# A two-layer vision-tower kernel: casting the high parts of the next pair's Q and K on ScalarE

## The chip, the core and the metric

The kernel runs on one core of a Trainium2 chip. The core has five engines that run their own instruction streams and meet at semaphores: TensorE (PE: matrix products and transposes), VectorE (DVE), ScalarE (ACT), GpSimd (POOL) and SyncE (SP), which issues most of the copies (DMA). The metric is the time of one execution on the device in microseconds; the kernel before took 1499.48 us as the median of three runs (1499.28 to 1503.58).

## The reference

Two transformer layers over 2 batches of 1024 tokens of 256 features. The first layer is a causal convolution over tokens, attention of 16 heads with rotary positions and a causal mask, and a mixture of 8 experts with one expert a token. The second is linear attention and a gated feed-forward layer. The change is in the first layer's attention:

```python
x = _layernorm(h)
q = jnp.einsum('bsd,hdk->bshk', x, W_Q) + b_Q
k = jnp.einsum('bsd,hdk->bshk', x, W_K) + b_K
v = jnp.einsum('bsd,hdk->bshk', x, W_V) + b_V
q = _apply_rotary(q, sin, cos)
k = _apply_rotary(k, sin, cos)
scores = jnp.einsum('bqhd,bkhd->bhqk', q, k) / ATTN_SCALE   # causal mask follows
z = jnp.einsum('bhqk,bkhd->bqhd', softmax(scores), v)
h = h + jnp.einsum('bqhd,hdm->bqm', z, W_O) + b_O
```

## The kernel before

The attention takes the 16 heads in 8 pairs. Products are made in fp16 with each operand split in a high part (the number rounded to fp16) and a low part (what the rounding left), so that a product is nearly as exact as in fp32. For one pair the work is:

- **Projection of Q and K** in eight blocks of 512 tokens, m = 0 to 7: Q for even m, K for odd, m = 0 to 3 for batch 0 and 4 to 7 for batch 1 (`project_qk`, TensorE). ScalarE adds the bias (`evac_qk`, tile `qf`). VectorE swaps the rotary partners (`swap`). GpSimd multiplies by cosine and sine (`q_cos`, `q_swap` in `rotate`). VectorE adds the two (`rotated`, tile `q_rot`). Then the high part `hi` is cast from `q_rot`, and the low part `lo_q` or `lo_k` is `q_rot` less `hi`. Both of these last steps are GpSimd's in the kernel before (lines 729 and 733). For the first pair alone, ahead of the loop, VectorE makes the low parts.
- **Spreading.** SyncE waits for the high and low parts of a batch and issues twelve copies that lay them out as matrix operands (`spread`: `Q2`, `K2`, `Qz` and `Kz`; `Kz` lies in the storage of the tile `XN`, and so the rows call it).
- **Row maxima.** TensorE computes all causal score tiles once in 36 pieces (`tile_scores`, line 1683), VectorE takes their maxima (line 1241), and the maxima give one shift for each row block, which is copied into `Qz`.
- **Steps.** 24 steps a pair: TensorE makes shifted scores (`scores`), ScalarE exponentiates (`exps`, tile `P`) and casts the high part of the result (`high`, `PT_hi`), VectorE makes the low part (`low`, `PT_lo`), TensorE multiplies by V two steps later (`times_V`). At the ends of sums ScalarE divides (`divide`, tile `z`).

Each engine's order is written out by hand. The table `BESIDE` says what further pieces stand beside each of the 24 steps: among them the projections of the next pair, in steps 0, 2, 3, 5, 7, 8, 10 and 12, its V blocks in steps 8, 9, 21 and 23, and its row maxima from step 11 on, the first of which need the copies of batch 0. On ScalarE step s consists of the exponential of step s + 1, the first two pieces beside it, the high part of step s, the third piece, and a division where a sum has ended. On VectorE the swap of m stands in m's own step and the sum `q_rot` two steps later; it waits for the low part of m - 1, and ScalarE's bias for m waits for it in turn, as two buffers are used in turn. On GpSimd the rotary terms of m come ahead of the high and low part of m - 1. SyncE's order in a pair is: the weights of the next pair, the shift of batch 1, the output weights, the copies of batch 0, those of batch 1, the next shift. The loop over pairs runs the body with the next pair prepared seven times (called turns here); the eighth pair prepares none.

Of the kernel before, what the change touches and what calls it, by code (L numbers as in the profile page):

```python
# [66 lines left out]
def build(nc, ins, where, out):  # L67
    f32, f16, bf16 = mybir.dt.float32, mybir.dt.float16, mybir.dt.bfloat16
    ALU, ACT, AX = mybir.AluOpType, mybir.ActivationFunctionType, mybir.AxisListType
    ctx = ExitStack()  # L70
    with ctx:
# [47 lines left out]
        with ExitStack() as st:  # L119
# [13 lines left out]
            q_rot = sb("q_rot", [128, 2, 512], stack=st)  # L133
            hi = sb("hi", [128, 2, N], f16, st)
# [155 lines left out]
        qk_rotated = sem("qk_rotated")  # L290
        qk_hi_ready = sem("qk_hi_ready")
# [121 lines left out]
        NS = len(STEPS)  # L413
# [3 lines left out]
        NQK, NV, NM = 8, 4, 36  # L417
# [29 lines left out]
        def beside(first, last):  # L447

            table, flat = [], []
            for s in range(NS):  # L450
                row = [u for u in BESIDE[s] if not (first and u[1] < 0) and not (last and u[1] > 0)]
                table.append(row)
                flat += row
            if last:
                table.append(AFTER)
                flat += AFTER
            whole = [u for row in BESIDE for u in row]
            before = [(k, d - 1, m) for k, d, m in whole[-2:]] if not first else [("max", 0, 22), ("max", 0, 23)]
            parity = 1 if first and (len(flat) - len(whole)) % 2 else 0
            out, i = [], 0  # L460
            for row in table:
                out.append([])
                for u in row:
                    prior = before[i] if i < 2 else flat[i - 2]
                    out[-1].append((u, 6 + (i + parity) % 2, prior))
                    i += 1
            return out
# [44 lines left out]
        def alone(eng):  # L512

            eng.sem_inc(passed[eng.engine], 1)
# [152 lines left out]
        def _(pool):  # L667
# [42 lines left out]
            def rotate(hp, first=False):  # L710

                for m in range(NQK + 1):
                    if m < NQK:
                        t0 = (m // 2) % 2 * 512
                        pool.wait_ge(qk_biased, NQK * hp + m + 1)
                        if not isinstance(hp, int) or NQK * hp + m > 0:
                            pool.wait_ge(qk_rotated, NQK * hp + m)
                        last = nc.gpsimd.tensor_tensor(q_cos[:, m % 2, :], qf[:, m % 2, :], rope[:, 0, t0:t0 + 512], ALU.mult)  # L718
                        if not first:
                            pool.wait_ge(partners_swapped, NQK * hp + m + 1)  # L720
                            last = nc.gpsimd.tensor_tensor(q_swap[:, m % 2, :], q_swap[:, m % 2, :], rope[:, 1, t0:t0 + 512], ALU.mult)  # L721
                        last.then_inc(rope_terms_ready, 1)
                    if m >= 1:
                        k = m - 1
                        part = hi[:, k % 2, k // 2 * 512:k // 2 * 512 + 512]
                        dst = lo_q if k % 2 == 0 else lo_k
                        pool.wait_ge(qk_rotated, NQK * hp + k + 2)
                        alone(pool)
                        nc.gpsimd.tensor_scalar(part, q_rot[:, k % 2, :], 1.0, 0.0, ALU.mult, ALU.add).then_inc(qk_hi_ready, 1)  # L729
                        if first:  # L730
                            continue
                        pool.wait_ge(qk_hi_ready, NQK * hp + k + 1)
                        nc.gpsimd.tensor_tensor(dst[:, k // 2 * 512:k // 2 * 512 + 512], q_rot[:, k % 2, :], part, ALU.subtract).then_inc(qk_lo_ready, 1)

            permute(0)
# [93 lines left out]
        def _(act):  # L829
# [69 lines left out]
            def evac_qk(hp, m, b):  # L899
                act.wait_ge(qk_projected, NQK * hp + m + 2)  # L900

                if not isinstance(hp, int) or NQK * hp + m > 1:
# [3 lines left out]
                nc.scalar.activation(qf[:, m % 2, :], bank(b), ACT.Identity,  # L906
                                     bias=b_in[:, m % 2, bass.ds(hp, 1)]).then_inc(qk_biased, 1)

            def evac_v(hp, par, m, b):
                act.wait_ge(v_projected, NV * hp + m + 2)  # L910
                nc.scalar.activation(V_hi[:, par, 4 * m:4 * m + 4, :, 0:64], bank(b).rearrange("p (t h d) -> p t h d", t=4, h=2), ACT.Copy).then_inc(v_hi_ready, 1)
# [49 lines left out]

            def pair(hp, par, first, last):
                units = beside(first, last)
                for s in range(NS):
                    if s + 1 < NS:
                        exps(hp, s + 1, first)
                    elif not last:
                        exps(hp + 1, 0, False)
                    evac_beside(hp, par, units[s][:2])
                    high(hp, s, first)  # L970
                    evac_beside(hp, par, units[s][2:])
                    for n, e in enumerate(ENDS):
                        if e + 3 == s:
                            divide(hp, n, first)
                        elif e + 3 == s + NS and not first:
                            divide(hp - 1, n, False)
                if last:
                    divide(hp, 7, False)
                    evac_beside(hp, par, units[NS])
# [1091 lines left out]
```

## Time and profile before

| what | value |
| --- | --- |
| median of 3 runs | 1499.48 us (1499.28 to 1503.58) |
| the profiled execution | 1496.75 us |
| its span | 1494.9 us, granted TensorE clock 0.894 of full speed |
| busy: TensorE / VectorE / ScalarE / GpSimd | 1131.3 / 1015.0 / 687.8 / 540.6 us |
| chain that ended last | issue 30%, VectorE 23%, TensorE 23%, GpSimd 7%, SyncE's queue 5%, ScalarE 4%, DMA 3% |
| attention stage | about 130 to 760 us of the span |

The profile is of one execution. The span runs from the first to the last instruction; the execution's own time is 1.85 us longer. The chain follows the work that ended last back from the end: its shares say where time passed on that one path, and "issue" is time in which an engine waited for nothing that the profile shows. Busy shares are means over stages with different limits, so a stage is read by its own rows.

### The profile page before, as it was taken

Reading aid. Unit: us, or ns where it says so; the run is one execution under the profiler, and the core shown is the slowest. Engines: PE = TensorE matmul, PEld = TensorE weight load, DVE = VectorE, ACT = ScalarE, POOL = GpSimd, SP = SyncE. Lnnn points to the kernel's source line nnn. Section 1 sums busy time; section 2 is a strip of 40 time slices with the busy share of each in tenths; the row PEclk is TensorE's granted clock in tenths of the full one; section 3 lists DMA queues with packets and bytes.
Section 4 is the critical chain, followed back from the end, with each engine's and each line's share of the span. In section 5 each row is a group of like instructions: output and inputs, shape, how many; then the busy total and the mean of one; then the engine's idle time right before and its main releaser. Section 6 shows DMA issues by size and latency. Waiting matters only on the chain.

```text
span 1494.9 us, 34114 instructions
## 1 busy us (share of the span) xinstructions
PE 1131.3 (76%) x11474; PEld 793.9 (53%) x11475; DVE 1015.0 (68%) x2172; ACT 687.8 (46%) x1386; POOL 540.6 (36%) x597
## 2 busy tenths in 40 slices
PE   5866788787787877788887506999946999974855
PEld 5732465565555555555565305777734666642433
DVE  6888878777687876888775361111126888867997
ACT  2431656665566655656567522333312433343332
POOL 7242836547173562736500050000043233203331
PEclk9976989999999999999999857999977999987577
DMA  4523120302203022220300753010030000000000
GB/s 146 191 54 78 47 54 5 82 17 47 56 22 70 11 53 51 47 54 5 76 12 2 227 199 110 29 35 32 29 95 12 0 0 0 1 1 8 14 14 22
DMA packets 72006, 75.02 MB, mean 50 GB/s; under 512 B 34916, under 2 KB 53479, under 8 KB 71751
## 3 DMA queue, kind: packets, MB, share of 16 engines
q1 hardware_dynamic: 69240, 66.16, 16.3%
q0 software_dynamic: 2640, 7.21, 1.4%
q8 instruction: 75, 1.23, 0.4%
q14 instruction: 51, 0.42, 0.1%
HBM read 37.89 MB, written 10.22 MB: 32 GB/s over the span
## 4 chain that ended last, share of the span: by engine, by line
issue 30%; DVE 23%; PE 23%; POOL 7%; DVEq 5%; SPq 5%; ACT 4%; DMA 3%; POOLq 0%; ACTq 0%
DVE row_max L1241 5%; DVE PT_lo L1255 4%; PE banks L1724 3%; PE banks L1683 3%; PE banks L1740 2%; PE banks L1931 2%; DVE Lr L1557 2%; PE banks L1648 2%; PE banks L1706 2%; PE banks L1707 2%; POOL sorted_x L752 2%; POOL hi L729 1%; DVE AT_lo L1464 1%; PE banks L1657 1%; ACT AT_hi L1061 1%
## 5 line engine op out<-in xcount | busy, mean ns | idle before, releaser
L1241 DVE TENSOR_REDUCE row_max<-banks 128x4 f32<-128x512 f32 x288 | 190.7, 683 | 81.3 <-PE banks L1683 59.0
L1255 DVE TENSOR_TENSOR PT_lo<-P,PT_hi 128x1024 f16<-128x1024 f32 (+1 forms) x192 | 222.9, 1164 | 3.4 <-ACT PT_hi L927 3.2
L919 ACT ACTIVATE P<-banks 128x1024 f32<-128x1024 f32 (+1 forms) x192 | 156.0, 813 | 142.1 <-DVE PT_lo L1255 120.1
L1683 PE MATMUL banks<-K,Q 128*128 128x256 f16 (+3 forms) x480 | 127.1, 315 | 90.2 <-DMA XN<-lo_k 41.5
L927 ACT ACTIVATE PT_hi<-P 128x1024 f16<-128x1024 f32 (+1 forms) x192 | 161.1, 839 | 0.3 <-PE banks L1724 0.2
L1706 PE MATMUL banks<-Q,K 128*128 128x512 f16 (+3 forms) x384 | 130.1, 339 | 4.4 <-DMA Qz<-shift 3.2
L1724 PE MATMUL banks<-V_hi,PT_hi 128*128 128x65 f16 x1152 | 128.9, 197 | 4.4 <-DVE PT_lo L1255 4.4
L1724 PE MATMUL banks<-V_lo,PT_hi 128*128 128x64 f16 x1152 | 128.8, 195 | 0.0
L1724 PE MATMUL banks<-V_hi,PT_lo 128*128 128x65 f16 x1152 | 128.4, 196 | 0.0
L1707 PE MATMUL banks<-Qz,XN 128*128 128x512 f16 (+3 forms) x384 | 126.9, 338 | 0.0
L1683 PEld LDWEIGHTS banks<-K,Q 128*128 128x128 f16 x480 | 47.5, 102 | 137.6 <-DVE row_max L1241 64.9
L1724 PEld LDWEIGHTS banks<-V_hi,PT_hi 128*128 128x128 f16 x1152 | 109.7, 100 | 14.3 <-DVE PT_lo L1255 6.0
L1648 PE MATMUL banks<-xnT,w_qk 128*128 128x512 f16 x384 | 102.2, 409 | 16.9 <-issue 7.8
L718 POOL TENSOR_TENSOR q_cos<-qf,rope 128x512 f32<-128x512 f32 x64 | 88.8, 1388 | 70.8 <-ACT qf L906 70.8
L1724 PEld LDWEIGHTS banks<-V_lo,PT_hi 128*128 128x128 f16 x1152 | 108.7, 101 | 5.9 <-issue 1.1
L1724 PEld LDWEIGHTS banks<-V_hi,PT_lo 128*128 128x128 f16 x1152 | 108.7, 99 | 0.0
L791 POOL TENSOR_SCALAR qz<-qkT,cst 128x256 f32<-128x256 f32 x128 | 59.1, 482 | 126.1 <-DVE qkT L1448 126.1
L1860 PE MATMUL banks<-W,xnT 128*128 x368 | 85.5, 385 | 12.3 <-issue 12.0
L721 POOL TENSOR_TENSOR q_swap<-q_swap,rope 128x512 f32<-128x512 f32 x56 | 82.0, 1464 | 26.8 <-DVE q_swap L1208 26.8
L1860 PEld LDWEIGHTS banks<-W,xnT 128*128 128x128 f32 x368 | 68.0, 190 | 26.0 <-issue 17.7
L729 POOL TENSOR_SCALAR hi<-q_rot 128x512 f16<-128x512 f32 x64 | 63.6, 994 | 49.5 <-DVE q_rot L1214 49.5
L906 ACT ACTIVATE qf<-banks,b_in 128x512 f32<-128x512 f32 x64 | 43.9, 685 | 74.0 <-PE banks L1648 49.2
(276 smaller groups left out, 2995.3 us busy)
## 6 DMA issues: line engine op xcount, KB each, us to landing
W<-in_L_ffn_W SPq DMA_DIRECT2D x16, 1024.0 KB, 12.6
x_in<-in_x SPq DMA_DIRECT2D x16, 512.0 KB, 3.9
K<-hi SPq DMA_DIRECT2D x64, 128.0 KB, 2.4
Q<-hi SPq DMA_DIRECT2D x32, 128.0 KB, 2.3
Q<-lo_q SPq DMA_DIRECT2D x32, 128.0 KB, 2.3
Qz<-hi SPq DMA_DIRECT2D x32, 128.0 KB, 2.4
XN<-lo_k SPq DMA_DIRECT2D x32, 128.0 KB, 2.4
sorted_x<-zeros POOLq DMA_DIRECT2D x23, 128.0 KB, 4.2
```

Of the source, the lines that this page charges most:

```text
L718: last = nc.gpsimd.tensor_tensor(q_cos[:, m % 2, :], qf[:, m % 2, :], rope[:, 0, t0:t0 + 512], ALU.mult)
L721: last = nc.gpsimd.tensor_tensor(q_swap[:, m % 2, :], q_swap[:, m % 2, :], rope[:, 1, t0:t0 + 512], ALU.mult)
L919: nc.scalar.activation(P[:, s % 3, 0:w], bank(2 * (s % 2), 2)[:, 0:w], ACT.Exp).then_inc(probs_ready, 1)
L927: nc.scalar.activation(PT_hi[:, s % 3, 0:w], P[:, s % 3, 0:w], ACT.Copy).then_inc(PT_hi_ready, 1)
L1241: nc.vector.tensor_reduce(row_max[:, h, 4 * u:4 * u + 4], bank(at).rearrange("p (c t) -> p c t", c=4), AX.X, ALU.max).then_inc(row_max_rea ...
L1255: nc.vector.tensor_tensor(PT_lo[:, s % 3, 0:w], P[:, s % 3, 0:w], PT_hi[:, s % 3, 0:w], ALU.subtract).then_inc(PT_lo_ready, 1)
L1648: last = nc.tensor.matmul(bank(b), w_qk16[:, k, m % 2, c, :], x[:, c, m // 2 * 512:m // 2 * 512 + 512], start=(c == 0 and k == 0 and x is ...
L1683: last = nc.tensor.matmul(dst, Q2[:, par, h, b * T + q * 128:b * T + (q + 1) * 128], K2[:, par, h, b * T + ks[0] * 128:b * T + (ks[-1] + 1 ...
L1706: nc.tensor.matmul(dst, K2[:, par, h, keys], Q2[:, par, h, queries], start=True, stop=False)
L1707: last = nc.tensor.matmul(dst, Kz[:, par, h, keys], Qz[:, par, h, queries], start=False, stop=True)
L1724: last = nc.tensor.matmul(bank(4 + n % 2)[:, c:c + wide], X[:, s % 3, cols], V[:, par, 8 * b + k, h, 0:wide], start=first, stop=True, skip ...
L1860: nc.tensor.matmul(bank(6 + u)[:, 0:256], gelT[:, u, f, :], W2[:, bass.ds(e, 1), f, :].rearrange("p a f -> p (a f)"), start=(f == 0), stop ...
```

## The change

In the turns that prepare a next pair, the cast of the high part leaves GpSimd. A new function of ScalarE, `high_qk`, waits for the sum `q_rot` and casts it with an activation into the same tile, counting the same semaphore. It stands three steps behind the step that projects the block, as the last piece of that step ahead of a division: for m = 0 to 7 in steps 3, 5, 6, 8, 10, 11, 13 and 15. GpSimd's low part now waits for that semaphore from ScalarE; what it does and its place behind the rotary terms of the following block are as before. The preparation of the first pair, ahead of the loop, still casts on GpSimd.

```diff
                         dst = lo_q if k % 2 == 0 else lo_k
-                        pool.wait_ge(qk_rotated, NQK * hp + k + 2)
-                        alone(pool)
-                        nc.gpsimd.tensor_scalar(part, q_rot[:, k % 2, :], 1.0, 0.0, ALU.mult, ALU.add).then_inc(qk_hi_ready, 1)
                         if first:
+                            pool.wait_ge(qk_rotated, NQK * hp + k + 2)
+                            alone(pool)
+                            nc.gpsimd.tensor_scalar(part, q_rot[:, k % 2, :], 1.0, 0.0, ALU.mult, ALU.add).then_inc(qk_hi_ready, 1)
                             continue
                         pool.wait_ge(qk_hi_ready, NQK * hp + k + 1)
+                        alone(pool)
                         nc.gpsimd.tensor_tensor(dst[:, k // 2 * 512:k // 2 * 512 + 512], q_rot[:, k % 2, :], part, ALU.subtract).then_inc(qk_lo_ready, 1)
...
+            def high_qk(hp, m):
+                act.wait_ge(qk_rotated, NQK * hp + m + 2)
+                alone(act)
+                nc.scalar.activation(hi[:, m % 2, m // 2 * 512:m // 2 * 512 + 512], q_rot[:, m % 2, :], ACT.Copy).then_inc(qk_hi_ready, 1)
...
             def pair(hp, par, first, last):
                 units = beside(first, last)
+                steps = [s for s in range(NS) for u in BESIDE[s] if u[0] == "qk"]
                 for s in range(NS):
...
                     high(hp, s, first)
                     evac_beside(hp, par, units[s][2:])
+                    if not last and s - 3 in steps:
+                        high_qk(hp + 1, steps.index(s - 3))
```

What moves is shown by two places of the engines' orders. ScalarE in step 8 before (`P` the exponential, `qf` the bias of m = 5, `PT_hi` the high part of step 8, `V_hi` the first V block, then step 9's exponential):

```order
L919 ACTIVATE P<-banks 128x1024
L900 REGISTER_ALU
L906 ACTIVATE qf<-banks,b_in 128x512
L927 ACTIVATE PT_hi<-P 128x1024
L910 REGISTER_ALU
L911 ACTIVATE V_hi<-banks 128x8x64
L914 REGISTER_ALU
L919 ACTIVATE P<-banks 128x896
```

and the same step after:

```order
L925 ACTIVATE P<-banks 128x1024
L901 REGISTER_ALU
L907 ACTIVATE qf<-banks,b_in 128x512
L933 ACTIVATE PT_hi<-P 128x1024
L916 REGISTER_ALU
L917 ACTIVATE V_hi<-banks 128x8x64
L913 ACTIVATE hi<-q_rot 128x512
L920 REGISTER_ALU
L925 ACTIVATE P<-banks 128x896
```

The cast of m = 3 has come in between the V block and the exponential of the next step; nothing else has changed its place.

GpSimd before, for the rotary terms of m = 4 and the split of m = 3:

```order
L715 REGISTER_ALU
L718 TENSOR_TENSOR q_cos<-qf,rope 128x512
L721 TENSOR_TENSOR q_swap<-q_swap,rope 128x512
L729 TENSOR_SCALAR hi<-q_rot 128x512
L733 TENSOR_TENSOR lo_k<-q_rot,hi 128x512
```

and after:

```order
L715 REGISTER_ALU
L718 TENSOR_TENSOR q_cos<-qf,rope 128x512
L721 TENSOR_TENSOR q_swap<-q_swap,rope 128x512
L734 TENSOR_TENSOR lo_k<-q_rot,hi 128x512
```

The cast is gone from GpSimd's order and the low part stands directly behind the sine terms.

## Rows read from the trace of the kernel before

**Rows 1.** Chain of waits, turn 3 (start us, us, engine, tile, line).

```profile
350.02 1.17 POOL lo_k L733
...
351.28 0.55 SPq L568
...
359.35 2.33 DMA XN<-lo_k
...
365.19 1.39 PE banks L1648 x6
```

**Rows 2.** TensorE's timeline, turns 2, 3; windows (us, busy, granted clock, DMA share, GB/s).

```profile
274.97 0.23 PE L1683 MATMUL banks<-K,Q 128*128 128x128 f16 x1 [2.54 <-DMA XN<-lo_k]
...
276.76 1.46 PE L1648 MATMUL banks<-xnT,w_qk 128*128 128x512 f16 x6
...
361.73 0.23 PE L1683 MATMUL banks<-K,Q 128*128 128x128 f16 x1 [3.75 <-DMA XN<-lo_k]
...
268.00:282.00 14.00, 10.95 (x153) 1.00 0.36 83
...
355.00:368.00 13.00, 9.25 (x101) 0.87 0.35 82
```

**Rows 3.** Who waited for whom (us in total, times, longest).

```profile
PE banks L1683 <- DMA XN<-lo_k: 41.5, 8, 15.2
```

**Rows 4.** Lines of ScalarE, 130 to 750 us (busy, mean ns, idle before).

```profile
L919 ACT ACTIVATE P<-banks 128x896 f32<-128x896 f32 (+2 forms) x165 | 133.9, 812 | 128.4 <-DVE PT_lo L1255 108.2 <-issue 13.6 <-PE banks L1709 6.0
```

**Rows 5.** Lines of GpSimd, 130 to 750 us.

```profile
L729 POOL TENSOR_SCALAR hi<-q_rot 128x512 f16<-128x512 f32 x56 | 56.8, 1014 | 38.1 <-DVE q_rot L1214 38.1
```

**Rows 6.** GpSimd's timeline, turn 3.

```profile
332.34 1.16 POOL L733 TENSOR_TENSOR lo_q<-q_rot,hi 128x512 f16<-128x512 f32 x1
...
349.02 0.92 POOL L729 TENSOR_SCALAR hi<-q_rot 128x512 f16<-128x512 f32 x1
...
371.04 0.61 POOL L729 TENSOR_SCALAR hi<-q_rot 128x512 f16<-128x512 f32 x1
```

**Rows 7.** ScalarE's timeline, turn 3.

```profile
338.02 1.05 ACT L927 ACTIVATE PT_hi<-P 128x1024 f16<-128x1024 f32 x1
338.96 0.48 ACT L919 ACTIVATE P<-banks 128x384 f32<-128x384 f32 x1
...
342.43 0.93 ACT L937 ACTIVATE z<-banks,inv_sum 128x64 f32<-128x64 f32 x4 [2.14 <-DVE inv_sum L1260]
...
351.48 0.60 ACT L911 ACTIVATE V_hi<-banks 128x512 f16<-128x512 f32 x1 [0.46 <-PE banks L1657]
351.98 0.91 ACT L919 ACTIVATE P<-banks 128x896 f32<-128x896 f32 x1
```

**Rows 8.** ScalarE's and GpSimd's timelines, turns 1, 2 and 7.

```profile
175.55 0.91 ACT L919 ACTIVATE P<-banks 128x896 f32<-128x896 f32 x1
...
175.17 1.16 POOL L733 TENSOR_TENSOR lo_k<-q_rot,hi 128x512 f16<-128x512 f32 x1
...
266.42 0.91 ACT L919 ACTIVATE P<-banks 128x896 f32<-128x896 f32 x1
...
263.13 1.46 POOL L733 TENSOR_TENSOR lo_k<-q_rot,hi 128x512 f16<-128x512 f32 x1
...
713.90 0.91 ACT L919 ACTIVATE P<-banks 128x896 f32<-128x896 f32 x1
...
710.50 1.15 POOL L733 TENSOR_TENSOR lo_k<-q_rot,hi 128x512 f16<-128x512 f32 x1
```

**Rows 9.** VectorE's timeline, turn 3.

```profile
329.63 2.15 DVE L1255 TENSOR_TENSOR PT_lo<-P,PT_hi 128x896 f16<-128x896 f32 x1
...
339.27 1.01 DVE L1214 TENSOR_TENSOR q_rot<-q_swap,q_cos 128x512 f32<-128x512 f32 x1
340.20 1.27 DVE L1241 TENSOR_REDUCE row_max<-banks 128x4 f32<-128x512 f32 x2
...
389.11 1.08 DVE L1255 TENSOR_TENSOR PT_lo<-P,PT_hi 128x896 f16<-128x896 f32 x1
```

## The prediction

> **What bounds the kernel now.** The change lies in the attention stage alone, so I read that stage. Its pair loop has seven turns that prepare a next pair (turn 1 around 137 to 225 us, turn 3 around 314 to 402 us, turn 7 around 675 to 750 us); the eighth prepares none and is untouched. I took the chain of waits in turn 3 first, to see what ends last there; then who waited for whom, to see whether all turns do the same; then the timelines of ScalarE, GpSimd and VectorE around the place that the chain names.
>
> The chain says this. GpSimd finishes the low part of the fourth projection (m = 3, K of the first batch) at 350.02 + 1.17 = 351.19; SyncE at once begins its twelve copies of batch 0 at 351.28; the last is issued at 359.35 and has landed 2.33 later; TensorE starts the row-maximum scores of the next pair (step 11) at 361.73, after standing idle for 3.75 us [rows 1, 2]. So between GpSimd's last low part and step 11 there is a fixed tail of about 10.5 us, and what delays that low part delays the whole turn. It is so in every turn: the waits of this line for this DMA come to 41.5 us in 8 cases, of which 15.2 is the one ahead of the loop, so 26.3 us in seven turns [rows 3].
>
> ScalarE has slack on average: before its exponentials it sits idle 128.4 us in the stage, 108.2 of it waiting for VectorE [rows 4]. GpSimd spends 56.8 us on the 56 casts that are to go [rows 5]. From these sums alone the change looks like a gain. What decides is when in its order ScalarE comes to the cast.
>
> **The cast of m = 3.** Before, GpSimd does it at 349.02, right behind its rotation terms for m = 4, in 0.92 us, and the low part follows 0.08 later [rows 6]. After, ScalarE does it in step 8 (projection step 5, plus three), and the order places it behind all that this step holds: the exponential, the evacuation of m = 5, the high part of the probabilities, and the evacuation of the first V block. That V block waits for TensorE; it starts at 351.48, takes 0.60, and the next instruction starts at 351.98 [rows 7]. The cast goes where that next instruction stands. Its own duration I take as 0.60 us, that of the same 512 columns to fp16 in the V row [rows 7]. So: 351.98 + 0.60 + 0.08 hand-over + 1.16 for the low part (its duration when nothing disturbs it [rows 6]) = 353.82, against 351.18 before: 2.64 us later. The same reading in the other turns:
> - Turn 1: 175.55 + 1.84 = 177.39 against 175.17 + 1.16 = 176.33, so 1.06.
> - Turn 2: 266.42 + 1.84 = 268.26 against 263.13 + 1.46 = 264.59, so 3.67.
> - Turn 7: 713.90 + 1.84 = 715.74 against 710.50 + 1.15 = 711.65, so 4.09 [rows 8].
> - Turns 4, 5 and 6 repeat turn 3.
>
> Sum: 1.06 + 3.67 + 4 x 2.64 + 4.09 = 19.4 us. SyncE issues the same copies in the same order; they only begin later, and its queue holds nothing else that is due before them.
>
> **The cast of m = 1, and VectorE.** Steps 2 and 3 both project, so VectorE's rotation of m = 2 stands in step 5, and it waits for the low part of m = 1, whose cast ScalarE now does at the end of step 5. ScalarE's high part of step 5 starts at 338.02 and the next instruction at 338.96 [rows 7]: the cast runs from 338.96 to 339.56, the low part from 339.64 to 340.80, and the rotation, which ran at 339.27, can start at about 340.85. Queued behind it on VectorE are two row maxima (340.20 before [rows 9]), the top scores, and with them the transposes, the shift and the projection of m = 5 in front of our V block. That is 1.58 us at most. Against it stands that GpSimd's cast no longer disturbs VectorE: a low part of the probabilities of 896 columns took 2.15 us at 329.63 with GpSimd busy beside it and 1.08 at 389.11 with GpSimd idle [rows 9]; one of its two disturbers there is the cast of m = 0, so about half of 1.07 goes. 1.58 - 0.54 = 1.04, and the next two low parts lose a cast beside them too. Bounds 0 and 1.58; I take the middle, 0.8 us a turn: 5.6 us.
>
> **TensorE's clock behind the wait.** In turn 2 the wait was 2.54 us, the granted clock of the stretch 1.00 (2.4 GHz), and TensorE came from the first score to the next projection in 276.76 - 274.97 = 1.79 us [rows 2]. In turn 3 after 3.75 us of idling the clock of the stretch was 0.87, part of it at 1.2 GHz, and the same way took 365.19 - 361.73 = 3.46 us [rows 1, 2]. Turns 2 and 7 (whose wait is short too, as its low part is early by as much) would now idle some 6 us and fall like turn 3: 2 x 1.67 = 3.3 us. Bounds 0 and 3.3; I take 3.3, the nearest row.
>
> **What else is given or taken.** The other six casts on ScalarE: each adds about half a microsecond to its stream, and each ends where ScalarE next waits anyway (m = 1 and 2 ahead of the 342.43 division, which waits for VectorE [rows 7]; m = 4 and 5 while TensorE waits for the copies; m = 0, 6 and 7 ahead of exponentials that wait for VectorE [rows 4]). I cost them at nothing; uncovered it would be at most 6 x 0.5 x 7 = 21 us, which needs every cover gone. The rotation of m = 5 (step 10) waits for a cast in step 10 just as m = 2 does, but VectorE then has nothing to do until step 11's scores. Behind step 11, VectorE's low parts are free of GpSimd's casts: bounds 0 and 1.07 a turn [rows 9]; TensorE leads part of that stretch, so I take half, 0.5, and 7 x 0.5 = 3.5 us back.
>
> A rule of the Trainium skill speaks on this: GPSIMD Engine Reference, Key points, says that GpSimd shares its SBUF interfaces with VectorE and contends with VectorE instructions that have two SBUF inputs, as these low parts have. The trace agrees (1.08 against 2.15). Taken as the whole story it would give the second case below.
>
> **The sum.** 19.4 + 5.6 + 3.3 - 3.5 = 24.8 us. The profiled execution took 1496.75 us for a span of 1494.9 (1.85 us around it), so 1521.6 for such an execution; the median of the runs shown lies 2.7 above it, and on that I put the forecast: 1499.5 + 24.8 = 1524 us.
>
> **Rivals.**
> - *VectorE is the pacer and the relief wins (not slower).* A disturbed cast costs 1.014 us in the mean against 0.61 undisturbed [rows 5, 6]: 0.40 x 56 = 22.6 us of contention, and VectorE loses about as much. Were all of that on the path and the copies not, the time would be 1499.5 - 22.6 = 1477. It decides only if ScalarE has cast m = 3 by 348.94, when GpSimd is free of its rotation terms; the V block ends at 352.08, 3.1 us too late, and VectorE itself idles while TensorE waits. For it: VectorE's and GpSimd's long rows. 6 in 100 for faster.
> - *Delay and relief cancel.* If the relief ran its full 1.07 twice a turn (before and behind step 11) and the clock did not fall, 19.4 - 15 = 4.4 us are left: 1504, at the edge of no change. 7 in 100.
> - *The stalls are not covered.* The wait of m = 2 passes in full (7 x 1.58 = 11.1 instead of 5.6), no relief comes back, and the clock falls: 19.4 + 11.1 + 3.3 = 33.8, so 1533. For it: TensorE, ScalarE and VectorE stand in a ring there. 20 in 100.
> - *The forecast's own case*, 1524, with 1514 to 1530 as its range: 67 in 100.
>
> A measurement of this kernel can tell a change of about 0.3% (4.5 us) from none. Slower by more than that takes the last two cases: 0.87; within: 0.07; faster: 0.06. The range of 8 in 10 goes from the low bounds (19.4 - 7.5 = 12, rounded down for part of the cancelling case, 1508) to a little above the uncovered one, 1536.
>
> **What would show it.** In the changed kernel the casts stand on ScalarE at about 0.6 us each; in every turn the one of m = 3 stands right behind the first V evacuation; SyncE's copies of batch 0 begin right behind the low part that follows; TensorE's wait for that DMA grows from 26.3 us in seven turns to 40 or more, at a low clock behind it in all seven; VectorE's rotation of m = 2 has an idle time of about a microsecond before it that was not there. Wrong would be: a wait for that DMA as short as before, or step 11 beginning on something else than the copies.

## The result, and the profile after

The changed kernel takes 1521.75 us (median of 4 runs, 1513.80 to 1525.20) against 1499.38 (1496.53 to 1503.58) for the kernel before, run beside it: the medians are 22.4 us apart, and the ratio of the means is 1.0139, 95% interval 1.0091 to 1.0188. All ratios below are of means, over executions at the usual granted clock; one of the kernel with m = 1 and m = 3 on GpSimd (further down), 1612.69 us at 0.705, is left out of its ratio. The profiled execution took 1519.56 us, with a span of 1517.7 and a granted clock of 0.883 of full speed, against 1496.75, 1494.9 and 0.894 before.

From the page of the changed kernel, each engine's busy time, its share of the span and its instructions, and the row that splits the chain of waits by engine:

```profile
PE 1141.9 (75%) x11474; PEld 804.0 (53%) x11475; DVE 1017.6 (67%) x2172; ACT 717.5 (47%) x1442; POOL 481.9 (32%) x541
...
issue 28%; PE 26%; DVE 24%; ACT 5%; DVEq 5%; SPq 4%; POOL 4%; DMA 3%; ACTq 0%; POOLq 0%
```

The work has moved as the change says: GpSimd is 58.7 us less busy (540.6 before) and ScalarE 29.7 more (687.8 before). VectorE's busy time is much what it was (1015.0), TensorE's is 10.6 longer. No engine has much more to do, and yet the kernel is longer, so it is a matter of who waits.

ScalarE in turn 3 after (start us, duration us, engine, line, operation, tiles; in brackets the idle time ahead of it and what ended that). It answers to [rows 7]; line 913 is the new cast, first of m = 1, then of m = 3:

```profile
344.11 0.62 ACT L913 ACTIVATE hi<-q_rot 128x512 f16<-128x512 f32 x1
...
356.14 0.60 ACT L917 ACTIVATE V_hi<-banks 128x512 f16<-128x512 f32 x1 [0.45 <-PE banks L1666]
356.63 0.62 ACT L913 ACTIVATE hi<-q_rot 128x512 f16<-128x512 f32 x1
357.15 0.91 ACT L925 ACTIVATE P<-banks 128x896 f32<-128x896 f32 x1
```

GpSimd's timeline of the same turn, the low parts of m = 1 and m = 3, which answers to [rows 6]:

```profile
344.90 1.16 POOL L734 TENSOR_TENSOR lo_k<-q_rot,hi 128x512 f16<-128x512 f32 x1 [3.59 <-ACT hi L913]
...
357.43 1.17 POOL L734 TENSOR_TENSOR lo_k<-q_rot,hi 128x512 f16<-128x512 f32 x1 [3.07 <-ACT hi L913]
```

SyncE's queue behind it, the first two and the last of the twelve copies of batch 0, which answers to [rows 1]:

```profile
358.69 0.55 SPq L568 DMA_DIRECT2D Q<-hi  x1
359.28 1.24 SPq L569 DMA_DIRECT2D Q<-lo_q  x1
...
366.33 0.60 SPq L573 DMA_DIRECT2D XN<-lo_k  x1
```

And TensorE at step 11, which answers to [rows 2]:

```profile
368.70 0.29 PE L1692 MATMUL banks<-K,Q 128*128 128x128 f16 x1 [6.07 <-DMA XN<-lo_k]
```

Read from top to bottom this is one chain. The cast of m = 3 starts 0.49 us after the first V block has started, GpSimd has stood idle 3.07 us for it, the copies begin as its low part ends (358.60), and TensorE starts the row maxima 2.37 us after the last copy was issued, having waited 6.07 us where it waited 3.75. Who waited for whom (total us, times, longest) gives the same for all turns, and answers to [rows 3]:

```profile
POOL lo_k L734 <- ACT hi L913: 92.5, 20, 8.0
...
PE banks L1692 <- DMA XN<-lo_k: 58.1, 8, 15.1
```

Less the 15.1 ahead of the loop, TensorE waits 43.0 us in seven turns, where it waited 26.3. GpSimd now waits 92.5 us for ScalarE's casts in its `lo_k` rows alone.

To place the loss I measured three spans in each turn, by the starts and ends of such rows: from step 11 of the turn before to the start of the first V evacuation on ScalarE, from there to the end of GpSimd's low part of m = 3, and from there to step 11. Sums over seven turns, in us:

| kernel | step 11 to V block | V block to end of low part | low part to step 11 | seven turns |
| --- | --- | --- | --- | --- |
| before | 533.5 | -3.0 | 74.7 | 605.2 |
| after | 535.4 | +17.2 | 71.3 | 623.8 |

Of the 22.8 us between the two spans 18.6 lie here, 2.6 ahead of the first step 11 (119.92 against 117.33), and the remaining 1.6 behind the last. The loss is in the middle column: 20.2 us. Before, the low part of m = 3 was done 0.26 to 1.76 us ahead of the V block's start in six of the turns; after, it ends 2.45 or 2.46 us behind it in every one.

### The profile page after: what moved, and what is told of

It is laid out like the page before. It is cut to its first block, busy times and chain, and to the rows that moved or that the text cites. A ratio compares the mean times of both kernels' runs of the same rounds, so it can differ in the third digit from the quotient of the medians.

```text
span 1517.7 us, 34164 instructions
## 1 busy us (share of the span) xinstructions
PE 1141.9 (75%) x11474; PEld 804.0 (53%) x11475; DVE 1017.6 (67%) x2172; ACT 717.5 (47%) x1442; POOL 481.9 (32%) x541
## 4 chain that ended last, share of the span: by engine, by line
issue 28%; PE 26%; DVE 24%; ACT 5%; DVEq 5%; SPq 4%; POOL 4%; DMA 3%; ACTq 0%; POOLq 0%
DVE row_max L1250 6%; DVE PT_lo L1264 4%; PE banks L1749 3%; PE banks L1733 3%; PE banks L1692 3%; PE banks L1657 2%; PE banks L1940 2%; PE banks L1715 2%; PE banks L1716 2%; PE banks L1666 2%; DVE Lr L1566 2%; POOL sorted_x L753 2%; DVE AT_lo L1473 1%; ACT AT_hi L1070 1%; DVE m L1562 1%
## 5 line engine op out<-in xcount | busy, mean ns | idle before, releaser
L1264 DVE TENSOR_TENSOR PT_lo<-P,PT_hi 128x1024 f16<-128x1024 f32 (+1 forms) x192 | 227.3, 1187 | 3.4 <-ACT PT_hi L933 3.2
L721 POOL TENSOR_TENSOR q_swap<-q_swap,rope 128x512 f32<-128x512 f32 x56 | 92.2, 1646 | 17.3 <-DVE q_swap L1217 17.3
L1274 DVE TENSOR_TENSOR H<-banks,H 128x512 f32<-128x512 f32 x64 | 43.9, 687 | 52.0 <-PE banks L1749 51.8
```

The costliest lines, as they stand in the source:

```text
L1264: nc.vector.tensor_tensor(PT_lo[:, s % 3, 0:w], P[:, s % 3, 0:w], PT_hi[:, s % 3, 0:w], ALU.subtract).then_inc(PT_lo_ready, 1)
```

## The experiments

The theory was that the time follows the end of the low part of m = 3, because SyncE's copies start there and step 11 waits for all twelve. Its rival was load: that a cast on ScalarE costs wherever it stands, since ScalarE, TensorE and VectorE hold each other up. A third question was how much of the wait at step 11 is the copies' own order. Each comparison is against runs of the kernel before on the same chip.

**Only m = 3 back on GpSimd.** The other seven casts stay on ScalarE. The cast of m = 3 counts a semaphore of its own.

```diff
-                        pool.wait_ge(qk_hi_ready, NQK * hp + k + 1)
+                        if k == 3:
+                            pool.wait_ge(qk_rotated, NQK * hp + k + 2)
+                            alone(pool)
+                            nc.gpsimd.tensor_scalar(part, q_rot[:, k % 2, :], 1.0, 0.0, ALU.mult, ALU.add).then_inc(hi3_ready, 1)
+                            pool.wait_ge(hi3_ready, hp)
+                        else:
+                            pool.wait_ge(qk_hi_ready, hi_count(hp, k))
...
-                    if not last and s - 3 in steps:
+                    if not last and s - 3 in steps and steps.index(s - 3) != 3:
```

> Seven casts stay on ScalarE; that of m = 3 goes back to GpSimd, behind its rotation terms for m = 4. Theory (the place of m = 3's cast on ScalarE makes the copies of batch 0 late): the copies begin as early in the turn as in the kernel before or up to 1 us earlier, TensorE's wait for them falls from 42.9 us in seven turns to 26 or less, the time comes to 1488 to 1500 us. Rival (the casts load ScalarE, each taking about 0.6 us of its stream): seven eighths of the loss stay, about 1518 us.

Measured: 1505.82 us against 1497.35, ratio 1.0056 (1.0041 to 1.0071). That lies above the theory's range and below the rival's number. Most of the loss goes with this one cast, but some 8 us stay. GpSimd's timeline in turn 3, the low part of m = 1, then the cast and the low part of m = 3:

```profile
345.39 1.15 POOL L748 TENSOR_TENSOR lo_k<-q_rot,hi 128x512 f16<-128x512 f32 x1 [3.59 <-ACT hi L927]
...
354.81 0.92 POOL L743 TENSOR_SCALAR hi<-q_rot 128x512 f16<-128x512 f32 x1
...
355.92 1.16 POOL L748 TENSOR_TENSOR lo_k<-q_rot,hi 128x512 f16<-128x512 f32 x1 [0.18 <-POOL hi L743]
```

and ScalarE's first V block:

```profile
356.62 0.60 ACT L931 ACTIVATE V_hi<-banks 128x512 f16<-128x512 f32 x1 [0.46 <-PE banks L1680]
```

The low part of m = 3 ends at 357.08, 0.46 behind the V block's start, where before it ended 0.30 ahead of it. GpSimd does not wait for ScalarE here any more, so it comes late from further up: at m = 1 it had stood idle 3.59 us for ScalarE's cast, and everything in its queue has passed on from there. Over seven turns the middle column of the table is +3.6 instead of -3.0.

**Only m = 3 on ScalarE.** The other seven casts stay on GpSimd: the mirror image of the kernel above, with `== 3` for `!= 3` on ScalarE and the two branches of GpSimd exchanged.

```diff
                         if k == 3:
-                            pool.wait_ge(qk_rotated, NQK * hp + k + 2)
-                            alone(pool)
-                            nc.gpsimd.tensor_scalar(part, q_rot[:, k % 2, :], 1.0, 0.0, ALU.mult, ALU.add).then_inc(hi3_ready, 1)
                             pool.wait_ge(hi3_ready, hp)
                         else:
+                            pool.wait_ge(qk_rotated, NQK * hp + k + 2)
+                            alone(pool)
+                            nc.gpsimd.tensor_scalar(part, q_rot[:, k % 2, :], 1.0, 0.0, ALU.mult, ALU.add).then_inc(qk_hi_ready, 1)
                             pool.wait_ge(qk_hi_ready, hi_count(hp, k))
```

> Only the cast of m = 3 is ScalarE's, in the changed kernel's place; the other seven are GpSimd's. Theory: the copies begin 1.2 to 4 us later in each turn, about 20 us in seven, and the relief of VectorE by the other casts is gone: 1516 to 1528 us, no faster than the changed kernel. Rival (load of ScalarE): one eighth of the loss, about 1502 us.

Measured: 1525.23 us, ratio 1.0180 (1.0141 to 1.0219). One cast of eight brings the whole loss. ScalarE's cast of m = 3 in turn 3:

```profile
361.78 0.62 ACT L927 ACTIVATE hi<-q_rot 128x512 f16<-128x512 f32 x1
```

and the low part on GpSimd behind it:

```profile
362.58 1.16 POOL L748 TENSOR_TENSOR lo_k<-q_rot,hi 128x512 f16<-128x512 f32 x1 [4.87 <-ACT hi L927]
```

GpSimd stands idle 4.87 us for it. The middle column is +17.2, as in the changed kernel to the tenth. The rival's number (load: an eighth of the loss) is excluded.

**The same eight casts, m = 3 placed earlier in its step.** The cast stands right behind step 8's exponential, ahead of the evacuations of m = 5 and of the V block. ScalarE has the same load as in the changed kernel.

```diff
                         exps(hp + 1, 0, False)
+                    if not last and s == steps[3] + 3:
+                        high_qk(hp + 1, 3)
                     evac_beside(hp, par, units[s][:2])
...
-                    if not last and s - 3 in steps:
+                    if not last and s - 3 in steps and steps.index(s - 3) != 3:
                         high_qk(hp + 1, steps.index(s - 3))
```

> All eight casts on ScalarE, but that of m = 3 stands in step 8 directly behind the exponential, ahead of the evacuation of m = 5 for which ScalarE waits 1.9 us there anyway. Theory: the cast runs as soon as q_rot is there, the low part about 1 us earlier in the turn than in the kernel before, and with the relief of VectorE the time comes to 1483 to 1497 us. Rival (load of ScalarE): 1515 us or more.

Measured: 1497.75 us, ratio 1.0005 (0.9983 to 1.0026). The whole loss is gone with the load unchanged, which speaks against the rival. But no gain came either: the time lies 0.75 us above the theory's range. ScalarE did its part in time:

```profile
347.69 0.63 ACT L913 ACTIVATE hi<-q_rot 128x512 f16<-128x512 f32 x1
...
349.61 0.69 ACT L907 ACTIVATE qf<-banks,b_in 128x512 f32<-128x512 f32 x1 [1.29 <-PE banks L1659]
...
351.70 0.60 ACT L917 ACTIVATE V_hi<-banks 128x512 f16<-128x512 f32 x1 [0.45 <-PE banks L1668]
```

The cast is done at 348.32 and ScalarE still has 1.29 us to wait for TensorE. What came last is GpSimd's own queue, which had been pushed back at m = 1:

```profile
345.01 2.00 POOL L734 TENSOR_TENSOR lo_q<-q_rot,hi 128x512 f16<-128x512 f32 x1
346.98 1.72 POOL L718 TENSOR_TENSOR q_cos<-qf,rope 128x512 f32<-128x512 f32 x1
348.66 1.27 POOL L721 TENSOR_TENSOR q_swap<-q_swap,rope 128x512 f32<-128x512 f32 x1
349.88 1.48 POOL L734 TENSOR_TENSOR lo_k<-q_rot,hi 128x512 f16<-128x512 f32 x1
```

The low part of m = 3 ends 0.34 us ahead of the V block, no earlier than before (0.30).

**The same, with the copies of the high parts first.** SyncE issues the eight copies that read `hi` when the high parts are there, and the four that read low parts behind a second wait.

```diff
-                sp.wait_ge(qk_lo_ready, NQK * hp + 4 * b + 5)
...
                     sp.dma_start(Q2[own, par, h, tok], hi[own, 0, tok]).then_inc(operands_stacked[b], 16)
-                    sp.dma_start(Q2[other, par, h, tok], lo_q[own, tok]).then_inc(operands_stacked[b], 16)
+                    sp.dma_start(Qz[own, par, h, tok], hi[own, 0, tok]).then_inc(operands_stacked[b], 16)
                     sp.dma_start(K2[own, par, h, tok], hi[own, 1, tok]).then_inc(operands_stacked[b], 16)
                     sp.dma_start(K2[other, par, h, tok], hi[own, 1, tok]).then_inc(operands_stacked[b], 16)
-                    sp.dma_start(Qz[own, par, h, tok], hi[own, 0, tok]).then_inc(operands_stacked[b], 16)
+                sp.wait_ge(qk_lo_ready, NQK * hp + 4 * b + 5)
+                for h in range(2):
+                    own, other = slice(64 * h, 64 * h + 64), slice(64 - 64 * h, 128 - 64 * h)
+                    sp.dma_start(Q2[other, par, h, tok], lo_q[own, tok]).then_inc(operands_stacked[b], 16)
                     sp.dma_start(Kz[own, par, h, tok], lo_k[own, tok]).then_inc(operands_stacked[b], 16)
```

> As the run with m = 3 behind the exponential, and SyncE issues the eight copies of high parts as soon as they are ready and the four of low parts behind them. Theory (the tail of twelve copies sets step 11): the last copy is issued some 1.5 us earlier than with the old order, 7 turns: 1472 to 1490 us. Rival (with the cast in time something else ends the wait of step 11): no better than the run before it.

Measured: 1480.62 us, ratio 0.9876 (0.9840 to 0.9912), inside the expectation. SyncE's queue in turn 3, the first and the last high copy and the last low one:

```profile
344.42 0.54 SPq L566 DMA_DIRECT2D Q<-hi  x1
...
348.86 0.60 SPq L569 DMA_DIRECT2D K<-hi  x1
...
352.28 0.60 SPq L575 DMA_DIRECT2D XN<-lo_k  x1
```

and TensorE's wait:

```profile
PE banks L1696 <- DMA XN<-lo_k: 18.3, 8, 12.9
```

Eight of twelve copies are out before the low part is, and 5.4 us of waiting are left in seven turns.

**The copies alone held back.** The kernel before, its casts untouched, with one more wait of SyncE: the copies of batch 0 start only when ScalarE has evacuated the first two V blocks.

```diff
+                    sp.wait_ge(v_hi_ready, NV * (hp + 1) + 2)
+                    alone(sp)
                     spread(hp + 1, 1 - par, 0)
```

> The kernel before, all casts on GpSimd; SyncE alone waits, ahead of the copies of batch 0, for the evacuation of the second V block too. By the trace of before that holds the copies back by 2.2, 4.8, 3.7, 3.7, 3.8, 3.7 and 5.2 us in the seven turns, 27 in all, and touches nothing else. Theory (what delays these copies delays the turn, and TensorE's clock may fall on top): 1518 to 1535 us. Rival (some of the delay is hidden by other work at step 11): under 1512 us.

Measured: 1525.69 us against 1497.23, ratio 1.0192 (1.0170 to 1.0214), as expected. In turn 3 GpSimd ends the low part of m = 3 as ever, 1.34 us ahead of the V block:

```profile
357.95 1.57 POOL L735 TENSOR_TENSOR lo_k<-q_rot,hi 128x512 f16<-128x512 f32 x1
```

The first copy waits for the V blocks:

```profile
364.77 0.54 SPq L568 DMA_DIRECT2D Q<-hi  x1
```

and TensorE waits for the copies:

```profile
374.15 0.29 PE L1685 MATMUL banks<-K,Q 128*128 128x128 f16 x1 [6.79 <-DMA XN<-lo_k]
```

So a late start of the copies, with no cast moved, costs no less than the change does. Of the seven turns' +25.9 us, 22.2 lie between the low part and step 11 (96.9 against 74.7).

**The copies in order of readiness, in three kernels.** The four that read Q's high part go when that is there, then the two of Q's low part, the four of K's high part and the two of K's low part, each with its own wait. It stood on the changed kernel, on the kernel before, and on the one with m = 3 placed early. The diff is the same in all three:

```diff
-                sp.wait_ge(qk_hi_ready, NQK * hp + 4 * b + 4)
...
-                sp.wait_ge(qk_lo_ready, NQK * hp + 4 * b + 5)
+                sp.wait_ge(qk_hi_ready, NQK * hp + 4 * b + 3)
...
                     sp.dma_start(Q2[own, par, h, tok], hi[own, 0, tok]).then_inc(operands_stacked[b], 16)
+                    sp.dma_start(Qz[own, par, h, tok], hi[own, 0, tok]).then_inc(operands_stacked[b], 16)
+                sp.wait_ge(qk_lo_ready, NQK * hp + 4 * b + 4)
...
                     sp.dma_start(Q2[other, par, h, tok], lo_q[own, tok]).then_inc(operands_stacked[b], 16)
+                sp.wait_ge(qk_hi_ready, NQK * hp + 4 * b + 4)
...
                     sp.dma_start(K2[own, par, h, tok], hi[own, 1, tok]).then_inc(operands_stacked[b], 16)
                     sp.dma_start(K2[other, par, h, tok], hi[own, 1, tok]).then_inc(operands_stacked[b], 16)
-                    sp.dma_start(Qz[own, par, h, tok], hi[own, 0, tok]).then_inc(operands_stacked[b], 16)
+                sp.wait_ge(qk_lo_ready, NQK * hp + 4 * b + 5)
...
                     sp.dma_start(Kz[own, par, h, tok], lo_k[own, tok]).then_inc(operands_stacked[b], 16)
```

On the changed kernel:

> The changed kernel with the late cast of m = 3 left where it is; SyncE issues the six copies of Q, which need only m = 0 and 2, ahead of the wait for m = 3, then the four copies of K's high part, then the two of its low part. Theory (the late cast costs only through the twelve copies queued behind it): the tail behind the low part shrinks from about 10 to about 5 us, TensorE's wait at step 11 to under 2 us a turn: 1478 to 1492 us, faster than the kernel before. Rival (the late cast or ScalarE's load costs in another way too): 1500 us or more.

Measured: 1489.08 us against 1497.23, ratio 0.9936 (0.9911 to 0.9961), inside the expectation. On the kernel before:

> The kernel before with the same new order of copies, all casts on GpSimd. Theory (the tail of copies was the price, and the casts on ScalarE relieve VectorE by about 1 us a turn once it is gone): the wait at step 11 goes, 1478 to 1490 us, and some 5 to 9 us above the next run. Rival (with the tail gone it makes no difference where the casts are): within 0.3% of the next run.

Measured: 1483.38 us, ratio 0.9916 (0.9892 to 0.9940). On the kernel with m = 3 early:

> Casts on ScalarE with that of m = 3 behind the exponential, and the copies of Q first. Theory: all copies have landed before TensorE comes to step 11, the 5.4 us of wait that the order with the high parts first left are gone too: 1470 to 1481 us. Rival (nothing left to gain there): the same 1481 us.

Measured: 1478.53 us, ratio 0.9875 (0.9854 to 0.9895). TensorE's waits for the copies, in the changed kernel with this order:

```profile
PE banks L1702 <- DMA XN<-lo_k: 9.4, 7, 2.0
```

in the kernel before with it:

```profile
PE banks L1693 <- DMA XN<-lo_k: 0.7, 2, 0.5
```

and with m = 3 early:

```profile
PE banks L1704 <- DMA XN<-lo_k: 0.5, 2, 0.3
```

With ten of the copies ahead, the late cast of the changed kernel still delays the last two, and 9.4 us of its 43.0 are left. In the other two the wait for the copies is gone. Not all of it is gained. In the kernel before 26.3 us of waiting become 0.7 and the seven turns only 12.0 us shorter (593.2 against 605.2), because the ways from step 11, now earlier, to the third V block take 265.9 us instead of 254.6. Another 4.9 us come ahead of the loop, where the same order lets the first step 11 start at 112.42 instead of 117.33. The third kernel is no faster than the one with only the high copies first (0.9875 against 0.9876, in another batch), although that one waited some 5 us more in its turns.

**m = 1 back on GpSimd too.** The kernel with m = 3 on GpSimd left 8 us open, and its trace blamed m = 1. Here both casts are GpSimd's.

```diff
-                        if k == 3:
+                        if k in (1, 3):
...
-                    if not last and s - 3 in steps and steps.index(s - 3) != 3:
+                    if not last and s - 3 in steps and steps.index(s - 3) not in (1, 3):
```

> As the run with m = 3 back on GpSimd (1505.8 us), with the cast of m = 1 back on GpSimd as well; the other six on ScalarE. Theory (what was left there is the late cast of m = 1: GpSimd's low part of m = 1 began 10.4 us behind the rotation of m = 0 instead of 8.7, and its queue carried that on to m = 3): the low part of m = 3 ends 0.3 us or more ahead of the first V block as in the kernel before, against 0.5 behind it; 1490 to 1500 us. Rival (what was left is TensorE's clock behind the wait): 1503 to 1508 us.

Measured: 1500.85 us against 1497.65, ratio 1.0018 (1.0001 to 1.0036): 0.85 above the theory's range, below the rival's. The low parts of m = 1 and m = 3 on GpSimd in turn 3:

```profile
337.11 1.91 POOL L748 TENSOR_TENSOR lo_k<-q_rot,hi 128x512 f16<-128x512 f32 x1 [0.18 <-POOL hi L743]
...
348.84 1.16 POOL L748 TENSOR_TENSOR lo_k<-q_rot,hi 128x512 f16<-128x512 f32 x1 [0.18 <-POOL hi L743]
```

The stall at m = 1 is gone and the low part of m = 3 is 0.87 to 2.12 us ahead of the V block in turns 2 to 7 (0.70 behind it in turn 1). So m = 1 was what remained: its cast costs about 5 us (8.5 above the kernel before with it on ScalarE, 3.2 without, in different batches of runs). By which way is not told apart, as the clock of the rival changed too: the first six ways from step 11 to the third V block take 220.4 us here, 227.3 with m = 1 on ScalarE and 217.6 in the kernel before. And a low part that is earlier than before bought nothing: it ends 6.6 us earlier over the seven turns, TensorE waits 18.3 us there instead of 26.3, and the time is not shorter.

**The two fastest once more, side by side.** Nothing is edited; m = 3 early with the copies in order of readiness, and the kernel before with the same copies, on one chip.

> The kernel with all casts on ScalarE, m = 3 behind the exponential, copies of Q first, once more beside the next. Theory (once the copies are out of the way, the casts on ScalarE relieve VectorE): 1476 to 1482 us and 3 us or more below the next run. Rival: the same.

> The kernel before with copies of Q first, all casts on GpSimd, beside the run before it. Theory: 1481 to 1487 us. Rival: the same as the run before it.

Measured: 1481.55 us, ratio 0.9881 (0.9861 to 0.9900), and 1479.96, ratio 0.9868 (0.9849 to 0.9886). The lead of 5 us that the first had in the earlier batch has not come back. With the copies in this order it makes no difference that these runs can tell whether the casts stand on GpSimd or, with m = 3 early, on ScalarE. Both are some 1.2% faster than the kernel before, and neither owes that to the casts.

The three spans of the table above, for the kernels that keep the twelve copies behind one pair of waits and for the one with the high copies first (us, seven turns):

| kernel | step 11 to V block | V block to end of low part | low part to step 11 | seven turns |
| --- | --- | --- | --- | --- |
| only m = 3 on GpSimd | 534.2 | +3.6 | 72.9 | 610.6 |
| only m = 3 on ScalarE | 541.4 | +17.2 | 71.1 | 629.7 |
| m = 3 early | 530.0 | -2.1 | 74.8 | 602.7 |
| m = 3 early, high copies first | 537.1 | -2.0 | 52.9 | 588.0 |
| copies held back | 538.1 | -3.9 | 96.9 | 631.1 |
| m = 1 and m = 3 on GpSimd | 539.2 | -9.6 | 73.4 | 603.0 |

## Why the prediction came out, and where its steps failed

The forecast was 1524 us and the kernel took 1521.75. The term that carries it was right. Of the others the rotation's wait failed, the tail was taken for fixed, the clock's fall was mis-sized, and the relief had its size, place and reason wrong. Their errors cancel in part, to 18.7 us in the turns where 24.8 were forecast; another 4.2 us lie ahead of the first step 11 and behind the last, where the forecast had put nothing. That the time came within 3 us is luck in this measure. In us over the seven turns, forecast and measured in the two profiled executions:

| step | forecast | measured |
| --- | --- | --- |
| cast of m = 3 late | +19.4 | +20.2 |
| tail from low part to step 11 | 0 | -3.5 |
| VectorE's rotation of m = 2 waits | +5.6 | 0 |
| lower clock behind longer waits (measured: step 11 to the third V block) | +3.3 | +10.1 |
| relief of VectorE (measured: third V block to the next turn's first) | -3.5 | -7.6 |
| ahead of the first turn's V block | - | -0.5 |
| sum | +24.8 | +18.7 |

**The cast of m = 3: right.** The cast stands where the next exponential stood, 0.49 us behind the V block's start, as [rows 7] gave (351.98 less 351.48 is 0.50), and takes 0.62 where 0.60 was assumed. Its low part ends 2.46 behind the V block's start; by the forecast's working it would have been 0.50 + 1.84 = 2.34. The two kernels with m = 3 alone moved, there and back, and the one with the copies held back show that this delay, through the copies, is the loss.

**"A fixed tail of about 10.5 us": not quite fixed.** It was 9.96 to 11.15 before and 9.98 to 10.43 after. What shrank is single issues: in turn 3 of the kernel before one of the twelve copies took long,

```profile
354.43 1.66 SPq L573 DMA_DIRECT2D XN<-lo_k  x1
```

where after it the longest is the 1.24 shown above, and the rest are near 0.60. What makes a single issue long was not tried.

**VectorE's rotation of m = 2: the step fell.** The prediction said that it waits for the low part of m = 1. I had read the semaphore as starting at zero; the kernel sets it to one before the loop (`act.sem_inc(qk_lo_ready, 1)`, line 845), so the rotation of m waits for the low part of m - 2, whose buffer it overwrites, and the sentence ahead of the prediction that says m - 1 is wrong in the same way. VectorE's timeline after, turn 3, the low part of the probabilities that [rows 9] showed and the rotation of m = 2:

```profile
335.06 2.15 DVE L1264 TENSOR_TENSOR PT_lo<-P,PT_hi 128x896 f16<-128x896 f32 x1
...
344.15 0.67 DVE L1223 TENSOR_TENSOR q_rot<-q_swap,q_cos 128x512 f32<-128x512 f32 x1
```

The rotation starts at 344.15 with no idle time before it, while the low part of m = 1 only starts at 344.90. The late cast of m = 1 has its price elsewhere, on GpSimd's queue: the low part of m = 1 starts 10.44 us behind the rotation of m = 0 (334.46) where it started 8.69 behind it before, and the blocks that follow are later too. In the changed kernel this is hidden, as m = 3 is later still; with m = 3 put right it cost what stayed in the first experiment.

**The clock: slower as forecast, three times as much, and not shown to come of the wait.** From step 11 to the third V block the seven turns took 265.1 us against 254.6; the first six, which the sum counts, +10.1. The prediction gave 3.3 for turns 2 and 7. TensorE's clock in the 18 us behind step 11, turns 2 to 4 of the kernel before (window, us, busy us, instructions, granted clock, DMA share, GB/s):

```profile
274.97:292.97 18.00, 14.21 (x166) 1.00 0.09 21
361.73:379.73 18.00, 14.69 (x160) 0.91 0.05 12
454.65:472.65 18.00, 14.72 (x162) 0.92 0.06 15
```

and after:

```profile
279.44:297.44 18.00, 14.41 (x159) 0.92 0.01 1
368.70:386.70 18.00, 14.86 (x139) 0.74 0.01 2
465.08:483.08 18.00, 14.86 (x136) 0.69 0.01 1
```

Turn 2 fell from 1.00, all of it at 2.4 GHz, to 0.92, in the direction foreseen. Turn 7 did not: it had run at 0.81 already. Turns 3 and 4, and 5 like them, were taken as unchanged, and there the clock fell furthest, so that more than half of the stretch ran at 1.2 GHz. In the changed kernel the way from step 11 to the third V block is 36.4 us in turn 2 and 39.4 in turn 4, with the same work. The prediction had treated the low clock as one step, paid once: a turn that already paid was to pay no more. That the wait's growth brings the fall is not shown, and the other kernels speak against it. With the copies held back the waits were longer, the clock stood at 0.88 to 0.90 in six turns, and the seven ways took 257.2 us. Of the first six ways, 217.6 us in the kernel before, those with only m = 3 on ScalarE took 222.4 with 42.8 us of waiting in the seven turns; those with m = 3 early took 223.6 with 27.2, and those with m = 3 back on GpSimd 227.3 with 31.0. What these turns of the changed kernel have besides, no run told apart.

**The relief of VectorE: twice the size, at another place.** From the third V block to the next turn's first, six stretches took 250.5 us against 258.1. The prediction looked for it in the low parts of the probabilities, and put half of what one of them loses down to the cast of m = 0. It is not shorter: at 335.06 it still takes 2.15, with GpSimd's cast gone from beside it. The sine product on GpSimd in the kernel before:

```profile
329.22 1.62 POOL L721 TENSOR_TENSOR q_swap<-q_swap,rope 128x512 f32<-128x512 f32 x1 [1.75 <-DVE q_swap L1208]
```

and after:

```profile
334.63 1.62 POOL L721 TENSOR_TENSOR q_swap<-q_swap,rope 128x512 f32<-128x512 f32 x1 [1.74 <-DVE q_swap L1217]
```

The product ends at 330.84 and 336.25, and the low part 0.94 and 0.96 us behind it, with the cast next on GpSimd or without. So what it lost went by the product that was running when it began. The rotations show the same: of the 56 in the kernel before, 20 began while an instruction of GpSimd ran, ended 0.54 to 0.56 us after that instruction and took 1.01 to 1.75; the other 36 took 0.66 to 0.69.

What became shorter is the rotation of m = 2: 0.67 at 344.15 against 1.01 at 339.27 [rows 9]. Before, a low part ran on GpSimd until 339.74; after, GpSimd stands still there for 3.59 us, waiting for the cast of m = 1. Per stretch VectorE's rotations fall from 4.4 to 3.5 us, which would make 5.4 of the 7.6 if all of it lay on the path. That it hangs on the cast of m = 1 is shown by who has it: the six stretches take 249.6 and 249.0 with m = 1 on ScalarE (m = 3 on GpSimd, m = 3 early), 260.1 and 261.2 with m = 1 on GpSimd (both there, and only m = 3 on ScalarE). The same stall that pushes GpSimd's queue back gives VectorE a free stretch, and the two nearly cancel. The Trainium skill, GPSIMD Engine Reference, section 8 (Key points), says that GpSimd shares its SBUF interfaces with VectorE and contends with instructions of two SBUF inputs. The rotations agree (1.01 against 0.67); the low part of the probabilities, still 2.15 with one of GpSimd's two instructions beside it gone, shows that fewer of them there need not make it shorter, when the one that ran first stays.

**The other six casts: put at nothing, and near it.** The kernel with m = 1 and m = 3 on GpSimd has just these six on ScalarE, and lies 3.2 us above the kernel before.

**The signs named ahead of time.** The casts at 0.62 us, the place behind the V block, the copies right behind the low part, and 43.0 us of waiting (40 or more was named) all came. The clock behind it was below full in all seven turns, but so it had been in six of the seven before (0.77 to 0.92), so that this sign told little; it fell to 0.74 or 0.69 in three, and the other four stood at 0.82 to 0.92. The idle microsecond on VectorE did not come.

**The rivals.** That VectorE is the pacer and its relief wins, 1477 us, is excluded: relief of 7.6 us against a delay of 20.2. Its point of decision was well put, though: with m = 3 cast at 348.32, ahead of 348.94 (that kernel's V block stands 0.22 us later in time), the loss was gone. The gain was still missing: GpSimd, pushed back at m = 1, was not free until 349.88, and of the 9.1 us that the relief of VectorE gave in six stretches (249.0 against 258.1) 6.0 went again between step 11 and the third V block (223.6 against 217.6), at a clock of 0.72 and 0.69 in two of the six turns. That delay and relief cancel, 1504, needed a relief of 15 us and a clock that did not fall. That the stalls are not covered, 1533, needed the rotation's wait, which was not there.

**What stays open.** The 2.6 us ahead of the first step 11 lie before anything that was changed; the first step 11 came at 118.00 to 119.34 us in the five other kernels that issue the twelve copies in the old order, so I take it for scatter, without proof. The 1.6 us behind the last step 11 were not traced. Why equal waits leave the clock at different levels (below) was not settled.

## What to carry to other kernels

Before moving work to an engine with slack, find the last consumer in the chain and ask when the new engine reaches that instruction in its order: here one cast of eight, placed behind an evacuation that waits for TensorE, lost 1.8% alone, and placed earlier in its step, with the other seven beside it, lost nothing. Read a semaphore's first count as well as its waits before pricing a stall. And where one wait guards a row of copies, split it by what each copy reads: issuing the copies in order of readiness took 0.8 and 1.3% off the kernel before, in two batches of runs, and no placing of the casts alone took anything off it.

## What was not expected of the hardware

- The length of the wait does not by itself set the clock behind it. In the changed kernel the seven waits are all between 5.93 and 6.38 us and the clock of the next 18 us lies between 0.69 and 0.92. With the copies held back the waits are longer still (63.9 us with the 16.4 ahead of the loop, so 6.8 in the mean; 6.79 in turn 3 above) and six of seven turns stand at 0.88 to 0.90. In the kernel before, the two shortest waits, 2.54 and 2.63 us, stand ahead of 1.00 and 0.81, and with m = 3 early a wait of 4.11 us stands ahead of 0.69.
- ScalarE's cast of 512 columns takes 0.617 to 0.661 us, median 0.620, in all 56 cases. In the kernel before the same cast on GpSimd took 0.61 or 0.62 in the 28 cases in which no low part of the probabilities was running on VectorE as it began, and 0.92 to 1.59 in the 28 in which one was. A low part that began 0.01 us behind such a cast (283.44) left it at 0.61 and took 1.53 itself, so the one that began first ran undisturbed there.
- A copy's issue on SyncE's queue is about 0.60 us as a rule and now and then 1.2 to 2.4 in the kernels before and after, so that twelve in a row are a tail of 7.6 us (364.77 to 372.36 in turn 3 with the copies held back) or more before the last has been issued.
